# Self-attention and feed-forward as one schedule of slots, on one core

## The edit

Every piece of the feed-forward, of the projections and of the turning of weights gets a place in a table of 48 slots (`beside`). The first 32 slots each hold one unit of attention; beside the units of batch b run the second half of batch b-1's attention and the feed-forward of batches b-2 and b-1, and the projections of batch b+1. The last 16 slots hold pieces alone. PSUM is divided anew: one logits tile in place of two, one tile for turned exponentials, one for values, and two (`wide`, `narrow`) that all pieces take in turn. Two buffers per batch parity hold queries, keys, values and sums. ScalarE copies the turned exponentials in place of VectorE; turning is done in blocks of 64 rows; the four heads of a unit lie in two groups of 32 rows instead of one. The silu becomes a tanh with two multiplications on VectorE. GpSimd makes two sums with biases. The loops over batches are unrolled. The diff, cut to its core:

```diff
--- before.py
+++ after.py
+WEIGHT_PIECES = 9
 
 
 def head_of(u, h):
 
...
+
+
+
+
+
+def beside(t):
+
+    if t < 0:
+        return [("narrow", "turn_q", 0, 0), ("wide", "Q", 0, 0), ("wide", "K", 0, 0), ("narrow", "V", 0, 0)]
+    b, u = divmod(t, UNITS)
+    uses = ([("wide", "up", b - 2, 0), ("narrow", "turn_q", b + 1, 0)],
+            [("wide", "gate", b - 2, 1), ("narrow", "heads", b - 1, 1)],
+            [("narrow", "V", b + 1, 0), ("wide", "up", b - 2, 1), ("narrow", "turn_o", b - 1, 0)],
+            [("narrow", "project", b - 1, 0), ("wide", "turn_h", b - 2, 0)],
+            [("wide", "Q", b + 1, 0), ("narrow", "down", b - 2, 0)],
+            [("narrow", "heads", b, 0), ("wide", "K", b + 1, 0)],
+            [("wide", "turn_h", b - 2, 1), ("narrow", "turn_x", b - 1, 0)],
+            [("wide", "gate", b - 1, 0), ("narrow", "down", b - 2, 1)])[u]
+    uses = [use for use in uses if 0 <= use[2] < B]
+    if 1 <= t <= WEIGHT_PIECES:
+        uses.append(("narrow", "weight", 0, t - 1))
+    return uses
+
+
+USE = {}
+for _t in range(-1, SLOTS):
+    for _use in beside(_t):
+        USE[_use] = sum(use[0] == _use[0] for use in USE)
 
...
-    logits = [psum(f"logits{i}", [P, HG * T]) for i in range(2)]
+    logits = psum("logits", [P, HG * T])
     eT_ps = psum("eT_ps", [P, HG * TT * P])
...
-    turn_ps = psum("turn_ps", [P, 512])
...
-    std_done = sem("std_done")
-    rows_ready = sem("rows_ready")
-    turned_full = sem("turned_full")
...
+    @block.gpsimd
+    def _(pool):
+        pool.wait_ge(consts_in, 16 * 9)
+        for b in range(B):
+            ins = pool.tensor_tensor(x_beta[:, b * TT:(b + 1) * TT, :], x_sb[:, b * TT:(b + 1) * TT, :],
+                                     rows[:, 3, :].unsqueeze(1).broadcast_to((P, TT, DM)), ADD)
+        ins.then_inc(x_beta_ready, 1)
+        for b in range(B):
+            pool.wait_ge(xq_ready, b + 1)
+            if b >= 2:
+                pool.wait_ge(y_ready, b - 1)
+            pool.tensor_tensor(xq_bias[:, b % 2], xq[:, b], rows[:, 1, :].unsqueeze(1).broadcast_to((P, TT, DM)), ADD)\
+                .then_inc(xq_biased, 1)
+
     @block.vector
...
+        def largest(t):
+            dve.wait_ge(logits_full, t + 1)
+            dve.tensor_reduce(neg_top[:, t % 2, :], logits[:].rearrange("p (h k) -> p h k", k=T), AX.X,
+                              ALU.max, negate=True).then_inc(top_ready, 1)
...
+        def gated(b, half):
+            dve.wait_ge(tanh_ready, b * TT + half + 1)
+            dve.scalar_tensor_tensor(out=h_sb[:, half, :], in0=tanh_sb[:, half, :], scalar=1.0, in1=wide[:, 0:I],
+                                     op0=ADD, op1=MUL).then_inc(wide_free, 1)
+
+        def multiplied(b, half):
+            dve.wait_ge(wide_free, USE["wide", "gate", b, half] + 1)
+            dve.wait_ge(wide_full, USE["wide", "up", b, half] + 1)
+            dve.scalar_tensor_tensor(out=h_sb[:, half, :], in0=h_sb[:, half, :], scalar=0.5, in1=wide[:, 0:I],
+                                     op0=MUL, op1=MUL).then_inc(wide_free, 1)
+            dve.wait_ge(wide_free, USE["wide", "up", b, half] + 1)
+            scaled(link, blocked(h_sb[:, half:half + 1, :]), I // BLK)
+
...
+        for t in range(SLOTS):
+            b, u = divmod(t, UNITS)
+            if t < ALL_UNITS:
+                largest(t)
+            if u == 0:
+                if there(b - 2):
+                    multiplied(b - 2, 0)
+            elif u == 1:
+                if there(b - 2):
+                    quantise_h(b - 2, 0)
+                if there(b - 1):
+                    take_heads(b - 1, 1)
+                if there(b - 2):
+                    gated(b - 2, 1)
+            elif u == 2:
+                if there(b + 1):
+                    take_v(b + 1)
+                if there(b - 2):
+                    multiplied(b - 2, 1)
+            elif u == 3:
+                if there(b - 1):
+                    attended(b - 1)
+                if there(b - 2):
+                    quantise_h(b - 2, 1)
+            elif u == 4:
+                if there(b - 1):
+                    with_residual(b - 1)
+                if there(b + 1):
+                    take_q(b + 1)
+                if there(b - 2):
+                    finished(b - 2, 0)
+            elif u == 5:
+                if there(b):
+                    take_heads(b, 0)
+                if there(b - 1):
+                    quantise_x(b - 1)
+            elif u == 6:
+                if there(b + 2):
+                    make_xq(b + 2)
+            else:
+                if there(b - 1):
+                    gated(b - 1, 0)
+                if there(b - 2):
+                    finished(b - 2, 1)
+            if t < WEIGHT_PIECES:
+                quantise_weights(t)
 
...
+        def take_probs(t):
+            act.wait_ge(eT_full, t + 1)
+            copy(eT_sb[:, t % 2, :].rearrange("p (n a q) -> p a n q", a=2, q=P // 2),
+                 eT_ps[:].rearrange("p (a n q) -> p a n q", a=2, q=P // 2)).then_inc(eT_taken, 1)
...
+        def exponentials(t):
+            b, u = divmod(t, UNITS)
...
+        def unit_logits(t):
+            b, u = divmod(t, UNITS)
...
+            for h in (0, 2, 1, 3):
+                head = head_of(u, h)
+                r = head * FPAD % P
+                ins = pe.matmul(logits[:, h * T:(h + 1) * T],
+                                q_sb[r:r + FPAD, b % 2, head * FPAD // P, halves(u // (FH // HG))],
+                                k_sb[r:r + FPAD, b % 2, head * FPAD // P, :], start=True, stop=True)
+            ins.then_inc(logits_full, 1)
+
+        def turn_probs(t):
+            pe.wait_ge(exp_ready, t + 1)
+            if t:
+                pe.wait_ge(eT_taken, t)
+            for h in range(HG):
+                for s in range(TT):
+                    for a in range(2):
+                        rows64 = slice(a * P // 2, (a + 1) * P // 2)
+                        at = a * 512 + (h * TT + s) * P // 2
+                        ins = pe.transpose(eT_ps[:, at:at + P // 2], e_sb[rows64, t % 2, h, s * P:(s + 1) * P],
+                                           ident[rows64, rows64])
+            ins.then_inc(eT_full, 1)
+
...
+        def values(t):
+            b, u = divmod(t, UNITS)
+            pe.wait_ge(eT_taken, t + 1)
...
+        for t in range(SLOTS):
+            if t < ALL_UNITS:
+                unit_logits(t)
+            if 0 <= t - 1 < ALL_UNITS:
+                turn_probs(t - 1)
+            for use in beside(t):
+                further(use)
+            if 0 <= t - 1 < ALL_UNITS:
+                values(t - 1)
```

More of the change, by code:

```diff
@@ L865, in self_attention_and_ffn @@
[L865 to L871, removed]
+    avT_ps = psum("avT_ps", [P, 512])
@@ L873, in self_attention_and_ffn, with there @@
+    y_ready, row_done, out_done = sem("y_ready"), sem("row_done"), [sem(f"out_done{i}") for i in range(TT)]
     block = ctx.enter_context(nc.Block())
     HALVES = [(0, 512), (512, I - 512)]
[L876 to L881, removed]
+    MUL, ADD = ALU.mult, ALU.add
+    def there(b):
+        return 0 <= b < B
@@ L945, in _, with blocked @@
+        def blocked(t):
+            return t.rearrange("p a (k e) -> p a k e", e=BLK)
+        link = Chain(prep_step)
+        for i in range(B * TT):
+            ins = dve.bn_stats(stats0[:, i, :], x_sb[:, i, :])
+        link(dve.memset(eps1[:], EPS))
+        link(ins)
+        for i in range(B * TT):
+            ins = dve.bn_aggr(mv0[:, i, :], stats0[:, i, :])
+        ins.then_inc(var0_ready, 1)
         dve.memset(v2_sb[:], 0.0)
@@ L979, in _ @@
         dve.sem_inc(reduced_ready, 1)
[L981 to L985, removed]
-            dve.wait_ge(ffn_in, 16 * 3)
[L987 to L991, removed]
+        weighted(logit_scale[:], 1.0, (red, 0.1), (blue, 0.05), (yellow, 0.15))
@@ new lines, in _ @@
+        link(dve.tensor_scalar(logit_scale[:], logit_scale[:], FD ** -0.5, None, MUL))
+        weighted(out_scale[:], 1.0, (yellow, OUT_EPS))
+        weighted(gamma_scale[:], 1.0, (red, 0.1), (yellow, 0.05))
+        weighted(eps2[:], 1.0, (blue, 0.1))
+        link(dve.tensor_scalar(eps2[:], eps2[:], EPS, None, MUL))
+        link(dve.tensor_scalar(rows[:, 2, :], rows[:, 2, :], gamma_scale[:], None, MUL))
+        dve.wait_ge(std0_done, 1)
+        link(dve.reciprocal(rstd0[:], std0[:]))
+        dve.wait_ge(encoding_ready, 1)
@@ new lines, in _, with make_xq, take_q @@
+        link = Chain(dve_step)
+        def make_xq(b):
+            for half in range(TT):
+                i = b * TT + half
+                ins = dve.tensor_scalar(xq[:, b, half, :], x_sb[:, i, :], mv0[:, i, 0:1], rstd0[:, i:i + 1],
+                                        ALU.subtract, MUL)
+            link(ins)
+            dve.tensor_tensor(xq[:, b], xq[:, b], encoding[:], ADD).then_inc(xq_ready, 1)
+        def take_q(b):
+            dve.wait_ge(wide_full, USE["wide", "Q", b, 0] + 1)
+            for c in range(QC):
```

(280 more changed lines are left out.)

380 lines of the change are left out of this document (106 added, 274 removed).

## The program it belongs to

```python
x = x + xattn(layernorm(x), ctx)                      # not touched
def attn(x):                                          # 16 heads of 16, 256 rows, 4 batches
    x = x + pos_encoding
    Q, K, V = x @ Wq.T + bq, x @ Wk.T + bk, x @ Wv.T + bv
    a = softmax(Q K^T / sqrt(16) * scale_matrix)
    x = x + ((a @ V) * c) @ Wo.T + bo
    return (x - mean) / sqrt(var + eps) * gamma + beta
x = x + attn(layernorm(x))
def ffn(x):                                           # 256 -> 704 -> 256
    gate, up = fp4(x) @ fp4(w_gate).T, fp4(x) @ fp4(w_up).T
    return fp4(silu(gate) * up) @ fp4(w_down).T
x = x + ffn(layernorm(x))
```

## The kernel as it stood

| | |
|---|---|
| time, median of 3 runs | 2767.64 us (2766.24 to 2770.55) |
| the profiled execution's own time | 2766.53 us |
| its span in the profile | 2764.7 us |
| mean granted TensorE clock over the span | 0.962 of full speed |
| TensorE (PE) busy over the span | 2584.1 us, 93% |
| VectorE (DVE) busy | 2086.6 us, 75% |
| ScalarE (ACT) busy | 2050.6 us, 74% |
| GpSimd (POOL) busy | 117.8 us, 4% |

### Its profile

One profiled execution on the slowest core, in us unless ns is written; L12 is line 12 of the kernel. 1 busy time (PEld: TensorE's weight loads), 2 busy tenths in 40 slices (PEclk: granted clock), 3 DMA queues, 4 the chain that ended last, 5 costly groups with the idle time before them and its releaser, 6 DMA issues. The chain is left out here.

```text
span 2764.7 us, 69108 instructions
## 1 busy us (share of the span) xinstructions
PE 2584.1 (93%) x25812; PEld 1856.0 (67%) x25812; DVE 2086.6 (75%) x7733; ACT 2050.6 (74%) x3132; POOL 117.8 (4%) x268
## 2 busy tenths in 40 slices
PE   6999999999999999999999999999999995766865
PEld 3777777777777777777777777777777775544643
DVE  4877777777777777788788877777788775865555
ACT  4888888888888888888888888888888875223322
POOL 0000000000000000000000000000000000000000
PEclk9999999999999999999999999999999998678988
DMA  2000000020000000200000001000000001000000
GB/s 88 8 10 8 8 8 8 8 69 8 8 8 8 8 8 7 66 8 7 8 8 8 6 8 54 23 8 8 8 8 8 8 6 68 1 2 3 4 4 5
DMA packets 43882, 42.39 MB, mean 15 GB/s; under 512 B 24032, under 2 KB 38528, under 8 KB 43648
## 3 DMA queue, kind: packets, MB, share of 16 engines
q1 hardware_dynamic: 43648, 40.18, 4.9%
HBM read 39.12 MB, written 1.05 MB: 15 GB/s over the span
## 5 line engine op out<-in xcount | busy, mean ns | idle before, releaser
L360 DVE MAX8 cand<-scores 128x8 f32<-128x128 f32 x4096 | 825.6, 277 | 245.0 <-issue 244.9
L404 DVE SCALAR_TENSOR_TENSOR probs<-scores,top,probs 128x1024 f32<-128x1024 f32 x512 | 646.6, 1291 | 154.5 <-POOLq L307 154.5
L500 ACT ACTIVATE probs<-scores,neg_max 128x1024 f32<-128x1024 f32 x512 | 590.1, 1164 | 1.8 <-DVE neg_max L380 1.8
L476 ACT ACTIVATE scores<-ring 128x1024 f32<-128x1024 f32 x512 | 503.9, 1024 | 15.8 <-PE ring L635 7.4
L635 PE MATMUL ring<-keys,q_x 64*128 64x512 f32 x2048 | 510.0, 617 | 5.6 <-issue 5.6
L658 PE MATMUL o_acc<-pt,values 128*64 128x128 f32 x8192 | 505.4, 276 | 0.0
L476 ACT ACTIVATE pt<-ring 128x1024 f32<-128x1024 f32 x512 | 499.4, 1041 | 5.9 <-PE ring L650 5.9
L604 PE MATMUL ring<-wv_x,ctx_sb 128*128 128x128 f32 x4096 | 492.8, 279 | 0.1
L604 PEld LDWEIGHTS ring<-wv_x,ctx_sb 128*128 128x128 f32 x4096 | 468.6, 192 | 27.4 <-issue 26.4
L596 PE MATMUL ring<-ctx_sb,wk_x 128*128 128x512 f32 x1024 | 469.2, 601 | 0.0
L658 PEld LDWEIGHTS o_acc<-pt,values 128*64 128x64 f32 x8192 | 443.8, 137 | 17.3
(11 more groups left out here) (178 smaller groups left out, 1561.2 us busy)
## 6 DMA issues: line engine op xcount, KB each, us to landing
ctx_sb<-ctx_t SPq DMA_DIRECT2D x16, 1024.0 KB, 5.0
wq_x<-w_pack SPq DMA_DIRECT2D x32, 128.0 KB, 2.3
wk_x<-w_pack SPq DMA_DIRECT2D x32, 128.0 KB, 2.2
wv_x<-w_pack SPq DMA_DIRECT2D x32, 128.0 KB, 2.2
wo_x<-w_out SPq DMA_DIRECT2D x32, 128.0 KB, 2.0
x_sb<-x SPq DMA_DIRECT2D x1, 1024.0 KB, 5.9
out<-x_out SPq DMA_DIRECT2D x8, 128.0 KB, 1.7
gate_in<-w_gate SPq DMA_DIRECT2D x1, 768.0 KB, 6.5
```

What stands on the lines that cost most here:

```text
L360: last = dve.max(cand[:, h, head, 8 * k:8 * k + 8], scores[:, h, head, k * GRP:(k + 1) * GRP])
L404: dve.scalar_tensor_tensor(out=probs[:, head, chunk], in0=scores[:, par, head, chunk], scalar=top[:, par, head, TOPK - 1:TOPK], in1=probs[ ...
L476: return act.activation(dst, src, ACT.Copy)
L500: act.activation(probs[:, head, chunk], scores[:, par, head, chunk], ACT.Exp, bias=neg_max[:, par, head:head + 1], scale=float(D) ** -0.5, ...
```

## Forecast, written ahead of the run

No engine was taken as the limit behind the cross-attention: batches run serially and engines wait for one another. Six stretches there sum to 298 us instead of 398, 100 us less, giving 2668 us, range 2635 to 2712.

## On the chip

Run time went down by 3.0%.

The changed kernel takes 2686.32 us (median of 4 runs, 2682.08 to 2687.14) against 2767.76 before: a ratio of 0.9702, 95% interval 0.9685 to 0.9718, or 81 us less. The forecast was 2668 us, in a range of 2635 to 2712. The profiled execution's own time is 2682.08 us, the lowest of the four; against the profiled execution before, its span is 84 us shorter.

A forecast was written before the change was run, and what follows sets the result against it.

The forecast's parts named there:

- Waiting removed from a serial batch: Behind the cross-attention, units and another batch's pieces share the time; third and fourth stretches take 62 us each with waits.
- Logits overlap in two row groups: In the attention units, neighbouring logits matmuls overlap; of the 18 us a batch that logits cost, 8 come back.
- A chain of about 5 us a unit: With one logits tile, logits, largest, exponentials and the next unit's logits become a chain of about 5 us a unit.
- Copies moved to ScalarE, 9.8 us a batch off VectorE: In the units, copies of the exponentials, 1.22 us a unit, move from VectorE to ScalarE, about 9.8 us a batch.
- the stretches with little work beside: Second stretch, units beside half of batch 0's rest: 50 us; fifth, pieces without units: 40; last batch's feed-forward alone: 27.
- The way to slower: Each slot runs its unit's chain, then its pieces, in series: 440 us behind the cross-attention, 2810 us total; chance of slower 0.03.

## Looking back

### Why the prediction came out as it did

The main cause of the 81 us is the overlap of batches: units of one batch (a unit is the attention of 128 query rows and four heads) now run while pieces of two others fill the waits. With all the change's instructions kept but the pieces set behind the units instead of beside them, the kernel took 2844.6 us, more than the 2767.8 before. With the overlap kept but the old matmuls, it took 2709.1, so 2.25% of the 2.98% gained (this holds the other edits too: the copies that ScalarE took over, priced below, and the tanh and GpSimd's sums, which were not tried alone). The rest, some 20 us, are the packed matmuls (logits in two row groups, exponentials turned in blocks of 64 rows), and they count only together with the overlap: put alone into the kernel before, they gave a ratio of 1.0003 (0.9988 to 1.0019).

The forecast was a sum of six stretches of eight slots behind the cross-attention. In the first four a slot holds a unit and what runs beside it, in the last two only pieces. The measured sum was 311.9 us where 298 were forecast.

**Waiting removed from a serial batch: right.** A full stretch (one batch's worth of all work, the third and the fourth) was forecast at 62 us instead of 92.4; the two took 58.5 and 55.0. The forecast's floor near 58 (TensorE's 65.7 us a batch less 8) was too high: TensorE was busy 51.7 us in the first of them, as turning in blocks of 64 rows saves too (47.2 to 26.9 us over four batches), which the sum left out, and the other has no next batch to project.

**Logits overlap in two row groups: right in kind.** 8 us a batch were forecast; busy time fell from 72.5 to 45.6 us over four batches, 6.7 a batch. The Trainium skill, "TensorEngine Tiling (Array Packing)", Tiling Modes, says that different tiles can execute weight loads and matmuls in parallel; the trace agrees, with a mean of 484 ns for a matmul and 178 ns of busy time, where one row group had 446 and 283.

**A chain of about 5 us a unit: right as the least a slot takes.** The shortest slots took 4.7 and 4.9 us (2453.43 to 2458.15, 2544.35 to 2549.22). It does not set the usual slot, which takes 7.3 us in the third stretch.

**Copies moved to ScalarE, 9.8 us a batch off VectorE: named, but not in the sum.** The first stretch was forecast at 57 us from VectorE's 58.3 us of busy time before, which still hold these copies. VectorE was busy 53.0 us in a stretch of 60.2, so that 57 came near is in part luck. With the copies alone put back on VectorE the kernel took 2704.9 us, 18.6 more, about half of their 39 us.

**The step that failed: the stretches with little work beside.** The second stretch was forecast at 50 us and took 57.3; the fifth and sixth, pieces without units, at 40 and 27 and took 48.4 and 32.5. With 3.2 us in the first stretch that is 24 us too little, of which the two full stretches gave 10.5 back: the total came as near as it did because misses of both signs met. The forecast had no term for TensorE's clock. The granted clock was 0.73, 0.72, 0.75 and 0.88 in those four stretches (first, second, fifth, sixth). With two useless matmuls a unit in the first two, the clock there was 0.88 and 0.94, they took 57.5 and 54.3 us, and the kernel 2675.5. So the clock is 2.8 of the 3.2 us missed in the first stretch. In the second it is at least 3.0 of the 7.3: there the useless matmuls are themselves 6.0 us of the chain of waits (the work followed back from the last instruction, at each step to what released it). An estimate from the changed kernel's own rows points the same way: on that stretch's chain, TensorE's groups at 1.2 GHz are some 9 us longer than the same groups at 2.4 GHz (logits 2.0 us and 1.06, a gate product 4.66 and 2.56). So the clock can be the whole miss in the second stretch; that it is was not shown.

In the fifth and sixth nothing was tried; the chain of waits of the changed kernel there shows the same eight matmuls of the gate or up product at both clocks (start, length):

```profile
2612.58 5.07 PE wide L1337 x8
...
2639.48 5.03 PE wide L1337 x8
...
2647.76 2.58 PE wide L1337 x8
...
2659.06 4.28 PE wide L1337 x8
```

Three of these four lie wholly or partly at 1.2 GHz, 6.6 us more than at 2.58 each. That leaves 7.3 of the 13.9 us missed in the two. Their cause is open; 44 of the 81 us of chain there are VectorE's steps, and the forecast's 40 and 27 were not added up from rows.

**The way to slower** (units and pieces in series, 2810 us) is what the kernel with the pieces set behind the units shows at 2844.6, there with a granted clock of 0.52 in batch 1's units, which the forecast did not have in it; in the changed kernel it did not come about, because the tables of the three engines put pieces of other batches where the unit's chain waits.

The clock also explains, at least in part, why cheaper matmuls alone are worth nothing in the kernel before. With them a unit's logits took 2.08 us at 1.2 GHz from the third unit of a batch to the last, where the plain ones rise from the fourth on to 2.4 GHz and take 1.99; with two useless matmuls added to each unit they took 1.13 us from a batch's fourth unit on, and the kernel 2757.6 us instead of 2770.5. The Trainium skill, "TensorE: Matmul & The Clock Gate", Part 1, says that the throttled state is the default and that activity releases it. The runs agree that more work released it; yet matmul rows that followed each other without a gap from 2496 to 2520 us did not.

### What to carry to other kernels

When batches run one after the other and no engine is busy much over 70% of a batch, look for pieces of other batches to put into the waits before making any instruction cheaper. Making TensorE's work cheaper can cost it its clock: read the granted clock of the stretch after the change, not only the busy time, and compare the length of one unchanged matmul group in both. When a stretch sits at the low clock, a run with a few useless matmuls tells in one trace the least that the clock costs there; look whether the useless matmuls themselves have come onto the chain of waits.

### What the runs showed of the hardware that was not expected

Matmuls packed in row groups can leave no gap in TensorE's timeline and still run at 1.2 GHz: in the kernel before with packed matmuls, logits, turning and values followed each other from 2496 to 2520 us in units of 4.09 us, at a granted clock of 0.55 over all eight units. The plain matmuls, also without gaps, were granted 2.4 GHz from a batch's fourth unit on, and so were the packed ones once two matmuls of 128 x 256 stood between them. Whether it is the logits, the turning or both in their packed form that keep the clock down was not tried.
